# Attention products two units behind their turns, a fourth weight buffer, an earlier load of the third block's log counts, and value low parts spread over the first step

## The edit

The products of a unit are issued after the turn of the unit two later, across the border of a pair too, and a layer ends with two products. The weights go to four buffers, not three; the turned tiles keep their three banks. A pair's sum is copied and added one unit later. SyncE asks for the third block's log counts ahead of the wait for the values and ahead of the next weights. The low parts of the values are no longer made with the values but one a unit in the first block's step, and TensorE waits for the values only after the first score chunks of that step. The diff, whole:

```diff
@@ -1445,6 +1445,7 @@
     LAYERS, EPS = 4, 1e-5
     SCALE = float(1.0 / np.sqrt(D))
     S_BANKS = T_BANKS = 3
+    W_BUFFERS = 4
     UNITS, PAIR_CHUNKS, HALF, AHEAD = (NT + 1) // 2, 2 * NC, 256, 3
     LAST_PAIR = NT // 2
     BV, BO, GAIN, SHIFT = range(4)
@@ -1458,7 +1459,7 @@
         q, work = q_mem[:, 0:N], q_mem[0:T, :].rearrange("p (t d) -> p t d", d=D)
         spare = agg[0:T, 0:NT * D].rearrange("p (t d) -> p t d", d=D)
         row = [x[:, :, :].rearrange("p t d -> p (t d)")[:, 0:N], agg[0:T, 0:N], *(sbo(f"arow{k}", [T, N])[:, :] for k in range(2))]
-        wcol = [sbo(f"awcol{k}", [T, 2, 2 * HALF], FP32R) for k in range(T_BANKS)]
+        wcol = [sbo(f"awcol{k}", [T, 2, 2 * HALF], FP32R) for k in range(W_BUFFERS)]
         den = sbo("den3", [T, NT])
         stat = sbo("stat3", [T, 4, NT])
         w = sbo("w3", [D, 4, D])
@@ -1593,6 +1594,13 @@
         slot = lambda P, e, u: (u if single(P) else UNITS * (1 - e) + 1 + u) % T_BANKS
         chunk_of = lambda t: next(c for c in range(NC) if t in tiles_of(c))
 
+        def buffer_of(P, e, u):
+
+            if single(P):
+                return (u + 1) % W_BUFFERS
+            n = UNITS * (1 - e) + u
+            return {2 * UNITS - 2: 1, 2 * UNITS - 1: 2}.get(n, n % W_BUFFERS)
+
         def over_pairs(eng, step):
 
             step(0, 0)
@@ -1619,7 +1627,7 @@
 
         def operand(P, e, u, low):
 
-            buffer = wcol[slot(P, e, u)][:, :, :]
+            buffer = wcol[buffer_of(P, e, u)][:, :, :]
             if single(P):
                 buffer = buffer.rearrange("p t (a d) -> p (t a) d", a=2)
             at = low * buffer.shape[2] // 2
@@ -1655,17 +1663,17 @@
                 load_bias(1, 0)
                 for l in range(LAYERS):
                     last = l == LAYERS - 1
+
+                    def step(b, p):
+                        sp.wait_ge(scores_read, b * NC + (1 + LAYER_CHUNKS * l))
+                        load_bias(b, p)
+                    step(2, 1)
                     banks.done(sp, f"q{l}", NC)
                     banks.done(sp, f"v{l}", NC)
                     load_ahead(l, last)
-
-                    def step(b, p):
-                        sp.wait_ge(scores_read, b * NC + (1 + LAYER_CHUNKS * l))
-                        load_bias(b, p)
                     with sp.Fori(1, NT // 2) as i:
-                        step(2 * i, 1)
                         step(2 * i + 1, 0)
-                    step(NT - 1, 1)
+                        step(2 * i + 2, 1)
                     if last:
                         sp.wait_ge(turned_ready, TURNED_AHEAD + LAYER_UNITS * LAYERS)
                         load_rows(sp, x[:, :, :].rearrange("p t d -> p (t d)"), G["x_dram"], x_in)
@@ -1766,7 +1774,7 @@
                             pe.wait_ge(sum_read, P + (SUMS_AHEAD - 1 + PAIRS_OF * l))
                         pe.wait_ge(low_made, unit_no(P, u) + (1 + LOW_AHEAD + LAYER_UNITS * l))
                         wide = HALF if single(P) else 2 * HALF
-                        buffer = wcol[slot(P, e, u)][:, :, :].rearrange("p t d -> p (t d)")
+                        buffer = wcol[buffer_of(P, e, u)][:, :, :].rearrange("p t d -> p (t d)")
                         for j, t in enumerate(tiles(P, u)):
                             terms = ((vals_high, wide), (vals_low, HALF))
                             for n, (left, n_cols) in enumerate(terms if t == 0 else terms[::-1]):
@@ -1779,17 +1787,19 @@
 
                         for u in units(P):
                             ahead(P, e, u, scores)
+                            if single(P) and u == 0:
+                                banks.done(pe, f"v{l}", NC)
                             turn(P, e, u)
-                            if u:
-                                weigh(P, e, u - 1)
+                            if u >= 2:
+                                weigh(P, e, u - 2)
                             elif not single(P):
                                 before = P - 1
-                                weigh(before, 1 - e, units(before)[-1])
+                                weigh(before, 1 - e, units(before)[u - 2])
                     first(scores)
                     pe_rows(pe, banks, f"v{l}", [cols], [w[:, 2, :]])
-                    banks.done(pe, f"v{l}", NC)
                     over_pairs(pe, step)
-                    weigh(LAST_PAIR, 0, UNITS - 1)
+                    for u in (UNITS - 2, UNITS - 1):
+                        weigh(LAST_PAIR, 0, u)
 
                 def leave(l):
                     pe.wait_ge(sum_read, SUMS_AHEAD + PAIRS_OF * (l + 1))
@@ -1842,7 +1852,7 @@
                         for u in units(P):
                             act.wait_ge(turned_ready, unit_no(P, u) + (1 + TURNED_AHEAD + LAYER_UNITS * l))
                             act.activation(operand(P, e, u, 0), turned(P, e, u), ACT.Copy).then_inc(high_copied, 1)
-                            if u == 1 and not single(P):
+                            if u == 2 and not single(P):
                                 finish(P - 1, 1 - e)
                             if not single(P):
                                 for c in ((u + 2,) if u < 3 else (5, 6) if u == 3 else ()):
@@ -1899,12 +1909,13 @@
                                                  in1=k_high[:, a:z].bitcast(FP32), op0=ALU.add, op1=ALU.subtract
                                                  ).then_inc(banks.read["dve"], 1)
 
+                def low_values(l, c):
+                    ts = tiles_of(c)
+                    part = slice(ts[0], ts[-1] + 1)
+                    dve.wait_ge(v_rounded, NC * l + c + 1)
+                    dve.tensor_tensor(vals_low[:, part, :], v_whole[:, part, :], vals_high[:, part, :].bitcast(FP32), ALU.subtract)
+
                 def values(l):
-                    def low_values(c):
-                        ts = tiles_of(c)
-                        part = slice(ts[0], ts[-1] + 1)
-                        dve.wait_ge(v_rounded, NC * l + c + 1)
-                        return dve.tensor_tensor(vals_low[:, part, :], v_whole[:, part, :], vals_high[:, part, :].bitcast(FP32), ALU.subtract)
                     for c in range(NC):
                         ts = tiles_of(c)
                         bank = banks.full(dve, f"v{l}", c)
@@ -1913,9 +1924,6 @@
                                           ).then_inc(v_made, 1)
                         dve.wait_ge(v_made, NC * l + c + 1)
                         dve.sem_inc(banks.read["dve"], 1)
-                        if c:
-                            low_values(c - 1)
-                    chain(dve, post_marks, low_values(NC - 1))
 
                 def attend(l):
                     def maximum(P, e, half, c):
@@ -1955,8 +1963,10 @@
                     def step(P, e):
                         for u in units(P):
                             ahead(P, e, u, maximum)
+                            if single(P):
+                                low_values(l, u)
                             low_part(P, e, u)
-                            if u == 2 and not single(P):
+                            if u == 3 and not single(P):
                                 finish(P - 1, 1 - e)
                     first(maximum)
                     values(l)
```

## The program it belongs to

```python
h = x @ Wn + bn
for l in range(4):
    Q, K, V = h @ WQ[l] + bQ[l], h @ WK[l] + bK[l], h @ WV[l] + bV[l]
    scores = jnp.sum(Q[dst] * K[src], axis=-1) * scale
    seg_max = jax.ops.segment_max(scores, dst, num_segments=n)
    e = jnp.exp(scores - seg_max[dst])
    attn = e / jax.ops.segment_sum(e, dst, num_segments=n)[dst]
    messages = jax.ops.segment_sum(attn[:, None] * V[src], dst, num_segments=n)
    h = _layernorm(h + messages @ WO[l] + bO[l], ln_g[l], ln_b[l])
return h @ Wout + bout
```

## Baseline

| | before |
|---|---|
| median of three runs | 3109.26 us (3108.5 to 3112.21) |
| profiled execution | 3098.46 us, span 3096.7 us |
| TensorE matmuls (PE) busy | 2541.8 us, 82% |
| VectorE (DVE) busy | 2452.3 us, 79% |
| ScalarE (ACT) busy | 1959.3 us, 63% |
| one maximum of a score chunk, L1932, mean | 622 ns |
| one low part of weights, L1942, mean | 657 ns |
| one pair in the middle of a layer (start to start in the chain of waits) | 23.2 us |

### One profiled run, no edit

The page is one execution under the profiler, slowest core; times in us unless marked ns, Lnnn a source line. Parts: engine busy times, 40 slices in busy tenths (PEclk is TensorE's granted clock), DMA queues, the critical chain, the costliest instruction groups (busy, mean ns, idle before and its releaser), DMA issues. The chain is left out here.

```text
span 3096.7 us, 59422 instructions
## 1 busy us (share of the span) xinstructions
PE 2541.8 (82%) x19197; PEld 2084.3 (67%) x19197; DVE 2452.3 (79%) x5292; ACT 1959.3 (63%) x3958; POOL 219.9 (7%) x487
## 2 busy tenths in 40 slices
PE   0888888867458888888883899979998899979997
PEld 0555555546446666666662788859886798869886
DVE  7999999833579999899977677767776677767776
ACT  1666666621248888788873577747775577757774
POOL 3000000000000000000000111001110111001110
PEclk9999899977669999899996999989999999989998
DMA  1232333373063325432311333314331333314332
GB/s 42 74 130 89 130 120 120 134 243 125 9 180 120 111 105 162 128 125 105 107 64 65 115 143 141 131 43 144 131 143 65 111 143 143 129 44 146 145 127 60
DMA packets 87376, 355.52 MB, mean 115 GB/s; under 512 B 47453, under 2 KB 59541, under 8 KB 59796
## 3 DMA queue, kind: packets, MB, share of 16 engines
q1 hardware_dynamic: 87149, 352.59, 32.7%
HBM read 285.86 MB, written 65.67 MB: 114 GB/s over the span
## 5 line engine op out<-in xcount | busy, mean ns | idle before, releaser
L1844 ACT ACTIVATE awcol<-aturned 125x500 fp32r<-125x500 f32 (+2 forms) x652 | 372.8, 572 | 359.0 <-PE aturned L1761 354.4
L1942 DVE TENSOR_TENSOR awcol<-aturned,awcol 125x500 fp32r<-125x500 f32 (+2 forms) x652 | 428.2, 657 | 156.0 <-ACT awcol L1844 151.0
L1773 PE MATMUL asum<-awcol,vals_high 125*128 125x512 f32 (+1 forms) x1300 | 480.6, 390 | 6.9 <-DVE awcol L1942 4.2
L1366 PE MATMUL gturned<-ident,grow 125*125 125x125 f32 x2500 | 406.5, 304 | 27.5 <-ACT grow L1304 27.5
L1773 PE MATMUL asum<-awcol,vals_low 125*128 125x256 f32 x1300 | 406.2, 321 | 6.6 <-DVE awcol L1942 6.6
L1366 PEld LDWEIGHTS gturned<-ident,grow 125*125 125x125 f32 x2500 | 329.6, 203 | 104.3 <-issue 73.0
L1273 DVE SCALAR_TENSOR_TENSOR grow<-line,a_dst 125x3125 f32<-125x3125 f32 x100 | 347.5, 3475 | 29.7 <-DMA line<-lines_dram 22.5
L1304 ACT ACTIVATE grow<-grow,neg 125x3125 f32<-125x3125 f32 x100 | 290.4, 2904 | 122.7 <-DVE neg L1285 122.7
L1282 DVE CUSTOM_DVE_ANT_0 grow<-grow,bias 125x3125 f32<-125x3125 f32 x100 | 341.6, 3416 | 23.8 <-DMA bias<-bias_dram 9.5
L1344 PE MATMUL gparts<-gwcol,h_mem 125*32 125x125 f32 x5000 | 241.6, 288 | 113.9 <-ACT gwcol L1317 113.9
L1317 ACT ACTIVATE gwcol<-gturned 125x1000 f32<-125x1000 f32 x300 | 281.3, 1001 | 14.5 <-PE gturned L1366 14.4
(11 more groups left out here) (307 smaller groups left out, 4853.3 us busy)
## 6 DMA issues: line engine op xcount, KB each, us to landing
abias<-bias_dram SPq DMA_DIRECT2D x100, 1562.5 KB, 6.5
bias<-bias_dram SPq DMA_DIRECT2D x50, 1562.5 KB, 6.6
bias_dram<-lnrow SPq DMA_DIRECT2D x25, 1562.5 KB, 5.2
counts_dram<-pair SPq DMA_DIRECT2D x13, 1562.5 KB, 6.4
pair<-counts_dram SPq DMA_DIRECT2D x13, 1562.5 KB, 16.1
line<-lines_dram SPq DMA_DIRECT2D x8, 1367.2 KB
fixed<-kp SPq DMA_DIRECT2D x250, 4.0 KB, 1.7
agg<-counts_dram SPq DMA_DIRECT2D x2, 1367.2 KB
```

The source lines that it names most:

```text
L1366: last = pe.transpose(bank[q % RING][:, j // 4, j % 4 * T:(j % 4 + 1) * T], row[n % RING][:, t * T:(t + 1) * T], ident[0:T, 0:T])
L1773: last = pe.matmul(sum_ps[e][:, 0:n_cols], left[:, t, :], buffer[:, j * wide:j * wide + n_cols], start=(t == 0 and n == 0), stop=(t == NT ...
L1844: act.activation(operand(P, e, u, 0), turned(P, e, u), ACT.Copy).then_inc(high_copied, 1)
L1942: dve.tensor_tensor(operand(P, e, u, 1), turned(P, e, u), operand(P, e, u, 0).bitcast(FP32), ALU.subtract).then_inc(low_made, 1)
```

## Timing with the edit

Faster: a run takes 2.5% less time than it did.

The changed kernel takes 3031.16 us (median of four runs, 3025.79 to 3035.89) against 3108.88 us before on the same chip: a ratio of 0.975, 95% interval 0.9729 to 0.9772.

A forecast was written before the change was run, and what follows sets the result against it. The prediction took TensorE to bound the attention loop from the second pair on. Heads (36.8 us) and drain (8 us) gave about 45 us in total, so 3064 us, between 3054 and 3078.

The forecast's parts named there:

- the heads: Start of each layer: 10.4 us back in each of the first three layers, 5.6 in the last, sum 36.8 us.
- a pair was taken as bound by TensorE alone: Attention loop from the second pair on: a pair stays at 23.2 us, as its matmuls get no fewer; no gain.
- the drain: Last pair of a layer, without scores to fill TensorE: two units of lag hide some 8 of 10.8 us of waits.
- the limit of a layer's first step: Head after the change: VectorE limits the first step with 18.1 us of maxima and low parts, to about 2085.
- finishing a pair's sum a unit later: Some 44 steady pairs: ScalarE's exponentials delayed by over a microsecond each, ending at 3118 us; given little chance.
- The other fear: Fourth block's log counts, asked for only when the third block begins, come late: 1 to 2 us a layer; a smaller risk.

## Review

### Why the prediction was wrong in size

The direction was right, and the main cause was named: at the head of each layer TensorE stood still, first for the values and then, in the first three layers, for the third block's log counts. With the log counts asked for late again, and nothing else put back, the four transformer layers took 37.7 us more. The size was not right: 77.7 us came, 45 were forecast, and the time fell below the range.

Three stretches of a layer are told apart. The head runs from the layer norm's statistics of the layer before (in the first layer from its first projection) to the last unit of the first pair; nine pairs follow; the end is the last two pairs and the output projection. In the profiled executions the four layers gained 78.4 us, some 34 more than forecast: 14.9 in the nine pairs, where nothing was forecast, 15.5 in the ends, not 8, 46.0 in the heads, not 36.8, and 2.1 behind the last layer norm.

1. **The step that failed: a pair was taken as bound by TensorE alone.** It was said that from the second pair on the chain of waits stays on TensorE's matmuls and that the change makes these no fewer, so that the lag of two units could only help in the drain. A pair went from 23.2 to 22.8 us, which is 14.9 us over nine pairs in four layers, and two more borders a layer lie in the ends. The chain of waits of the kernel before already left TensorE at each border between pairs, once for ScalarE's copy and once for VectorE's low part:

```profile
2143.03 0.45 PE aturned L1761 x4
...
2143.50 0.60 ACT awcol L1844
...
2144.12 0.69 DVE awcol L1942
...
2144.86 0.97 PE asum L1773 x4
```

   The last unit of a pair has one tile, so its product is short, and with a lag of one the next pair's first product is due before its weights have been copied and lowered: turn, 0.60 us of ScalarE, 0.69 of VectorE, then the product. With the lag of one put back a pair took 23.2 us again; with a lag of one and only the first product of each pair put off it took 22.83. The kernel with the lag of one had the fourth buffer, which alone brings nothing, and the one that reached 22.83 us finished a pair's sum where the kernel before does, so the later finish is not the cause either.

2. **The wait was read from a figure that hides part of it.** TensorE's waits for the low parts came to 10.8 us in 37 times, and 8 us were put down for the drain. The lag was worth 31 us in pairs and ends: that much came back with a lag of one. This is the same border in the timeline of the kernel before:

```profile
2144.18 0.60 PE L1761 MATMUL aturned<-ident,arow 125*125 125x125 f32 x4
2144.86 0.50 PE L1773 MATMUL asum<-awcol,vals_high 125*128 125x512 f32 x1
```

   The turns' modelled end, 2144.78, leaves a gap of 0.08 us, and no wait is listed; but in the chain of waits that product's four matmuls take 0.97 us where the same four take 0.70 elsewhere, and the pair is 0.41 us shorter without it. The matmuls' modelled ends run over the wait and cover it. The ends gave 15.5 us, not 8. Of these 13.8 stayed away where only the borders were mended, so they belong to the lag inside the last two pairs, and only 1.8 to the borders. The last pair has no scores to fill TensorE. In its last units the chain of waits before the change went through both other engines in every second unit:

```profile
2358.37 0.45 PE aturned L1761 x4
...
2358.84 0.60 ACT awcol L1844
...
2359.46 0.69 DVE awcol L1942
...
2360.20 0.97 PE asum L1773 x4
2361.16 0.45 PE aturned L1761 x4
```

   From the first of these turns to the last it is 2.8 us, in which two units were done, and the timeline lists 0.26 us of idleness ahead of the product at 2360.20. In the last units of the changed kernel, with TensorE alone in the chain, one unit took 1.13 to 1.16 us.

3. **The heads gave 46.0 us, not 36.8.** VectorE was taken as the limit of a layer's first step, with 18.1 us of work, a sum of the durations of 14 maxima, seven low parts of weights and seven of values. VectorE's instructions overlap: in 15.00 us of that step after the change, the groups' busy times sum to 17.1 us, but VectorE was busy for 14.57 us, since the next instruction starts some 0.08 us before the end of the one before it. Nor was VectorE alone the limit, as TensorE was busy for 14.78 us of the same 15.00. With the low parts of the values put back ahead of the first step the heads took 25.2 us more, where a first step bound by VectorE alone would have cost the same either way. The values were whole a microsecond later than supposed: 2060.47 us, which is 2068.2 if both executions are laid together at the layer norm before, and not 2067. Together, the first pair's last unit came 12.3 us earlier in the second layer, not 10.4.

4. **The slow restart was left out.** After stops of 4.3 to 8.7 us in the second layer's head TensorE came back at a granted clock of 0.50 to 0.66, at or near the lower of its two levels, 1.2 GHz. The first six score matmuls of the first step took 2.55 us in the kernel with the low parts put back, and 1.19 in the changed kernel, where TensorE had not stood. With the counts late again the stretch behind the wait, up to the first pair's last unit, took 1.9 us longer in the second layer than in the changed kernel, on top of the wait itself. The Trainium skill, "TensorE: Matmul & The Clock Gate", part 1, has the array at 1.2 GHz by default and at 2.4 GHz once it has been busy; the windows of this case agree, with 0.50 after the wait for the transfer before the change and 1.00 throughout the first step after the change. A wait at the head therefore costs more than its length, and removing it gives more back.

5. **The causes put back alone.** With the log counts asked for late again the transformer took 37.7 us more, with the values' low parts ahead of the first step again 25.2 us more in the heads, with a lag of one 34.0 us more. They sum to 96.8 us, the change to 78.4: the first two share 10.0 us, since with both put back at once the transformer took 52.9 us more, and the lag helps a head without the waits (2.6 us). In the kernel with both waits and the lag of two the heads were 7.0 us longer than before the change, of which 5.0 are longer transfers. So the main cause is the head, with 46.0 of 78.4 us: the counts that no longer come late, then the values' low parts. The lag of two, on which the forecast put 8 us, is the second cause with about 31 us in pairs and ends.

6. **The risks named did not come.** It was feared that finishing a pair's sum a unit later would delay ScalarE's exponentials and end at 3118 us: the chain of waits of a steady pair after the change holds TensorE alone. The other fear, that the fourth block's counts, asked for when the third block begins, come late, did not come true either: VectorE's waits in the second layer's head name no transfer after the change.

The 2.1 us behind the last mark are no part of the mechanism: the first 24 matmuls of the kernel's last projection took 4.98 us before and 2.88 after, and 4.99 in the kernel with a lag of one but for the border. The granted clock in the 5 us from about their start was 0.57 before and 1.00 after.

### What to carry to other kernels

In a software pipeline look at its short units: where the last unit of a group is smaller than the others, the lag that covers a chain through two other engines elsewhere does not cover it there, and a whole extra unit of lag is cheap if a buffer is free. Judge a wait of TensorE, whose matmuls' ends are modelled, by the length of the work behind it in the chain (0.97 against 0.70 us) and by start-to-start distances, not by the listed idle time. Put a transfer whose reader stands on the path ahead of requests that are wanted a whole layer later, and count a stop of TensorE as the stop and a slow start.

### What the runs showed of the hardware

- The same 1562.5 KB transfer took 8.0 to 8.4 us behind nine weight requests when a loop's start, 0.3 us, lay between (three layers of the kernel before), and 9.75 to 9.9 us in three layers each of the two kernels where it followed the last weight request 0.04 us later; in the fourth layer of these two, behind four requests, 6.5 and 6.6 us. Why was not tried.
- VectorE's instructions overlap by some 0.08 us where nothing is waited for: in the first step after the change a maximum of 0.54 us starts at 2063.06 and the next at 2063.52. Summed durations of 41 instructions thus overstate a full stretch of 15 us by 2.5 us (17.1 against 14.57).
- After a stop, TensorE's granted clock was 0.66 (idle 4.3 us, kernel before), 0.53 (4.3 us, low parts put back), 0.50 (4.4 us, kernel before), 0.50 (6.5 us, both put back at once) and 0.50 (8.7 us, counts late again) in the first 2.7 to 4.5 us of work.
